# The last chunk's second layer in blocks of 128 tokens, tokens on the partitions

## The diff under test

The last chunk's base and adapter products take the tokens as the stationary operand and the weights as the moving one (512 columns), so that h stands with 128 tokens on the partitions and 512 features along the free axis. The token maximum is then a reduction along the free axis; the scale and its reciprocal are one column; ScalarE applies the reciprocal and the rounding constant, VectorE clips and makes bf16. Four products with an identity turn the block back, a fifth product of ones with a diagonal of the scales puts each token's scale on all partitions, and the ternary product follows, with the four output tiles of a block in one bank. GpSimd makes the number pattern for the identity at the start and has no reduction left in the last chunk. Output leaves in four stores, one for each block.

The diff, cut to its core:

```diff
-    BLOCKS = (slice(0, 192), slice(192, 384), slice(384, 512))
-    RESULTS = (slice(0, 384), slice(384, 512))
+    BLOCKS = tuple(slice(n * P, (n + 1) * P) for n in range(TOK // P))
...
-        bank_sets = ([acc[0], bank[1], bank[2], bank[3]], [bank[0], acc[1], acc[2], acc[3]])
-        LAST_XA_BANK = 0
-        H_SET = (0, 1, 0)
-        FFN_SET = (1, 1, 0)
-        def h_psum(n, m):
-            return bank_sets[H_SET[n]][m][:, BLOCKS[n]]
-        def ffn_psum(n, m):
-            return bank_sets[FFN_SET[n]][m][:, BLOCKS[n]]
+        XA_LAST = bank[0]
+        ROW_H = (bank[1], bank[2], bank[3], acc[0])
+        TURNED = (acc[1], acc[2], acc[1], acc[2])
+        ROW_FFN = (acc[3], bank[1], bank[2], bank[3])
+        SPREAD = (bank[0], bank[0], bank[0], acc[3])
+        row_amax, row_scale, row_recip = (per_row[:, i, :] for i in range(3))
+        rounded = [h[:, n, :] for n in range(len(BLOCKS))]
+        row_q = [deq[:, n // 2, :].bitcast(BF16)[:, (n % 2) * TOK:(n % 2 + 1) * TOK] for n in range(len(BLOCKS))]
+        diag = [gated[:, 0, blk] for blk in BLOCKS]
+        row_deq = [hid[:, n % 2, :].rearrange("p (m t) -> p m t", m=KD) for n in range(len(BLOCKS))]
...
-            for n, toks in enumerate(RESULTS):
-                for m in range(KD):
-                    sp.wait_ge(out_done, (c + n) * KD + m + 1)
-                    sp.dma_start(out[m * P:(m + 1) * P, c * TOK + toks.start:c * TOK + toks.stop],
-                                 xc[:, m, toks]).then_inc(stored[m], 16)
-            for m in range(KD):
-                sp.wait_ge(stored[m], (c + len(RESULTS)) * 16)
+            out_tiles = out.rearrange("(m p) t -> p m t", p=P)
+            for n, blk in enumerate(BLOCKS):
+                sp.wait_ge(row_out_done, n + 1)
+                sp.dma_start(out_tiles[:, :, c * TOK + blk.start:c * TOK + blk.stop], xc[:, :, blk]
+                             ).then_inc(row_stored, 16)
+            sp.wait_ge(row_stored, len(BLOCKS) * 16)
...
-            blk = BLOCKS[0]
+            def adapter_last(a, x, k, first, last):
+                return pe.matmul(XA_LAST[:], a[:, k, :], x[:, k, :], start=first, stop=last)
+            def row_h(n, k, x, w):
+                pe.matmul(ROW_H[n][:], x[:, k, BLOCKS[n]], w[:, k, :], start=(k == 0 and x is x1_hi and w is w_hi),
+                          stop=False)
+            def row_h_high(n, ks):
+                for k in ks:
+                    row_h(n, k, x1_hi, w_hi)
+                    row_h(n, k, x1_hi, w_lo)
+            def row_h_low(n):
+                for k in range(KD):
+                    row_h(n, k, x1_lo, w_hi)
+            def row_adapt(n):
+                for x, b in ((xa_hi, b_hi), (xa_hi, b_lo), (xa_lo, b_hi)):
+                    mm = pe.matmul(ROW_H[n][:], x[:, BLOCKS[n]], b[:], start=False, stop=x is xa_lo)
+                mm.then_inc(row_h_done, 1)
+            def turn(n):
+                pe.wait_ge(row_q_done, n + 1)
+                for m in range(KD):
+                    mm = pe.matmul(TURNED[n][:, m * P:(m + 1) * P], row_q[n][:, m * P:(m + 1) * P], ident_q[:],
+                                   start=True, stop=True)
+                mm.then_inc(turned, 1)
+            def spread(n):
+                pe.wait_ge(diag_done, n + 1)
+                pe.matmul(SPREAD[n][:, BLOCKS[n]], ones[:], diag[n], start=True, stop=True).then_inc(spread_done, 1)
+            def row_ffn(n):
+                pe.wait_ge(turned_out, n + 1)
+                for m in range(KD):
+                    for k in range(KD):
+                        mm = pe.matmul(ROW_FFN[n][:, m * P:(m + 1) * P], qw[:, k, m * P:(m + 1) * P],
+                                       q[:, k, BLOCKS[n]], start=(k == 0), stop=(k == KD - 1))
+                mm.then_inc(row_ffn_done, 1)
             pe.wait_ge(silu_done, CHUNKS * TILES)
             pe.wait_ge(hid_done, CHUNKS * TILES)
             for k in range(KD):
                 pe.wait_ge(x1_hi_done, c * KD + k + 1)
-                for a in (a_hi, a_lo):
-                    pe.matmul(bank[LAST_XA_BANK][:], a[:, k, :], x1_hi[:, k, :], start=(k == 0 and a is a_hi), stop=False)
-                for m in range(KD):
-                    for w in (w_hi, w_lo):
-                        pe.matmul(h_psum(0, m), w[:, k, m * P:(m + 1) * P], x1_hi[:, k, blk],
-                                  start=(k == 0 and w is w_hi), stop=False)
+                adapter_last(a_hi, x1_hi, k, k == 0, False)
+                adapter_last(a_lo, x1_hi, k, False, False)
+                row_h_high(0, (k,))
             for k in range(KD):
                 pe.wait_ge(x1_lo_done, c * KD + k + 1)
-                mm = pe.matmul(bank[LAST_XA_BANK][:], a_hi[:, k, :], x1_lo[:, k, :], start=False, stop=(k == KD - 1))
+                mm = adapter_last(a_hi, x1_lo, k, False, k == KD - 1)
             mm.then_inc(xa_done, 1)
-            for m in range(KD):
-                for k in range(KD):
-                    pe.matmul(h_psum(0, m), w_hi[:, k, m * P:(m + 1) * P], x1_lo[:, k, blk],
-                              start=False, stop=False)
-            h_base(1, h_psum(1, 1), BLOCKS[1])
-            h_base(2, h_psum(1, 2), BLOCKS[1])
-            for m in range(KD):
-                h_adapt(c, m, h_psum(0, m), BLOCKS[0])
-            h_base(3, h_psum(1, 3), BLOCKS[1])
-            pe.wait_ge(xa_masked, CHUNKS)
-            h_base(0, h_psum(1, 0), BLOCKS[1])
-            for m in range(KD):
-                h_adapt(c, m, h_psum(1, m), BLOCKS[1])
-            for m in range(KD):
-                pe.wait_ge(h_out, c * KD + m + 1)
-                h_base(m, h_psum(2, m), BLOCKS[2])
-            for m in range(KD):
-                h_adapt(c, m, h_psum(2, m), BLOCKS[2])
-            pe.wait_ge(h_out, (c + len(BLOCKS)) * KD)
-            for n, toks in enumerate(BLOCKS):
-                for m in range(KD):
-                    ffn_tile(m, ffn_psum(n, m), toks, 2 * (c + n))
+            row_h_low(0)
+            row_h_high(1, range(KD))
+            pe.wait_ge(xa_hi_done, c + 1)
+            pe.wait_ge(xa_lo_done, c + 1)
+            row_adapt(0)
+            row_h_low(1)
+            row_adapt(1)
+            row_h_high(2, range(KD))
+            turn(0)
+            turn(1)
+            spread(0)
+            spread(1)
+            row_h_low(2)
+            row_adapt(2)
+            row_ffn(0)
+            row_ffn(1)
+            row_h_high(3, range(KD))
+            row_h_low(3)
+            row_adapt(3)
+            turn(2)
+            pe.wait_ge(scale_out, 2)
+            spread(2)
+            row_ffn(2)
+            turn(3)
+            pe.wait_ge(row_deq_done, 1)
+            spread(3)
+            row_ffn(3)
...
             xa_high(CHUNKS - 1)
-            for n, toks in enumerate(BLOCKS):
-                for m in range(KD):
-                    copy_h((CHUNKS - 1 + n) * KD + m + 1, m, h_psum(n, m), toks)
-                if n == 0:
-                    act.wait_ge(x1_lo_done, CHUNKS * KD)
-                    for m in range(KD):
-                        act.activation(xc[:, m, :], xc[:, m, :], ACT.Identity, bias=bs[:, m:m + 1]
-                                       ).then_inc(biased, 1)
+            for m in range(KD):
+                act.wait_ge(x1_lo_done, (CHUNKS - 1) * KD + m + 1)
+                act.activation(xc[:, m, :], xc[:, m, :], ACT.Identity, bias=bs[:, m:m + 1]).then_inc(biased, 1)
+            def round_rows(n):
+                act.wait_ge(row_recip_done, n + 1)
+                act.activation(rounded[n], ROW_H[n][:], ACT.Identity, bias=rounder[:, 0:1],
+                               scale=row_recip[:, n:n + 1]).then_inc(row_rounded, 1)
+            def keep_scale(n):
+                act.wait_ge(spread_done, max(n + 1, 2))
+                act.activation(scale[:, BLOCKS[n]], SPREAD[n][:, BLOCKS[n]], ACT.Copy).then_inc(scale_out, 1)
+            round_rows(0)
+            round_rows(1)
+            keep_scale(0)
+            keep_scale(1)
+            round_rows(2)
+            round_rows(3)
+            keep_scale(2)
+            keep_scale(3)
...
-            def last_deq(n, m, psum, toks):
-                dve.wait_ge(ffn_done, (CHUNKS + n) * KD + m + 1)
-                dve.scalar_tensor_tensor(out=h[:, m, toks], in0=psum, scalar=wsum[:, 2:3],
-                                         in1=scale[:, toks], op0=ALU.mult, op1=ALU.mult).then_inc(deq_done, 1)
+            def row_scales(n):
+                col = slice(n, n + 1)
+                dve.wait_ge(row_h_done, n + 1)
+                dve.tensor_reduce(row_amax[:, col], ROW_H[n][:], AX.X, ALU.max, apply_absolute_value=True
+                                  ).then_inc(row_max_done, 1)
+                dve.wait_ge(row_max_done, n + 1)
+                dve.tensor_scalar(row_scale[:, col], row_amax[:, col], EPS, 1.0 / 127.0, ALU.max, ALU.mult
+                                  ).then_inc(row_scale_done, 1)
+                dve.wait_ge(row_scale_done, n + 1)
```

(87 more changed lines are left out.)

## The computation

```python
H = jnp.einsum('btd,od->bto', x, W)                  # 512 x 512, full precision
xa = jnp.einsum('btd,brd->btr', x, A_b)              # adapter of the batch, rank 16
h = H + jnp.einsum('btr,bor->bto', xa, B_b) * s_b    # the layer's input to quantisation
scale = jnp.maximum(jnp.max(jnp.abs(h), axis=-1, keepdims=True), EPS) / 127.0
q_x = jnp.clip(jnp.round(h / scale), -128.0, 127.0) * scale   # one scale per token
out = x + jnp.einsum('bsi,oi->bso', q_x, q_w) + bias          # q_w: ternary weights times alpha
```

## Baseline

| what | value |
| --- | --- |
| time, median of 3 runs (lowest to highest) | 707.93 us (707.29 to 707.94) |
| the profiled execution's own time | 708.69 us |
| its span in the profile | 706.5 us |
| TensorE busy / VectorE / ScalarE / GpSimd | 683.0 / 378.6 / 202.2 / 23.1 us |
| chain that ended last, TensorE's share | 93% |
| TensorE's wait at the start for the flags that GpSimd reduces | 7.5 us |

### One profiled run, no edit

How to read it: one execution, slowest core, us unless ns; L and a number is a source line. 1 busy time by engine, 2 the same in 40 slices (tenths; PEclk the granted TensorE clock), 3 DMA queues, 4 the chain that set the end, 5 groups by cost and what they waited for, 6 DMA issues and landing times.

```text
span 706.5 us, 8892 instructions
## 1 busy us (share of the span) xinstructions
PE 683.0 (97%) x3237; PEld 559.9 (79%) x3244; DVE 378.6 (54%) x492; ACT 202.2 (29%) x311; POOL 23.1 (3%) x35
## 2 busy tenths in 40 slices
PE   5899999999999999999999999999999999999993
PEld 3688888788887888878888788878888788887793
DVE  3487643845258261763527553483616726185448
ACT  4364322224221241213322142212422124121230
POOL 1110001000010000100001000100001000010010
PEclk9799999999999999999999999999999999999998
DMA  7375100032001220030100310002100200003001
GB/s 248 135 282 175 63 7 0 1 120 67 2 0 45 74 67 0 0 119 3 63 0 0 119 62 5 0 21 98 66 1 0 85 34 2 1 0 120 2 1 60
DMA packets 21419, 37.91 MB, mean 54 GB/s; under 512 B 6642, under 2 KB 7682, under 8 KB 21138
## 3 DMA queue, kind: packets, MB, share of 16 engines
q1 hardware_dynamic: 20834, 36.64, 15.1%
q10 hardware_dynamic: 464, 0.85, 0.4%
q0 software_dynamic: 96, 0.05, 0.1%
HBM read 29.15 MB, written 8.39 MB: 53 GB/s over the span
## 4 chain that ended last, share of the span: by engine, by line
PE 93%; DVE 3%; issue 3%; POOL 1%; ACT 0%; DVEq 0%; POOLq 0%
PE bank L384 46%; PE acc L384 22%; PE bank L423 5%; PE bank L422 5%; PE bank L421 5%; PE bank L348 4%; PE bank L453 3%; DVE per_token L773 1%; DVE per_token L781 1%; DVE h L789 0%; PE bank L594 0%; DVE h L791 0%; DVE xc L926 0%; DVE q L794 0%; PE bank L591 0%
## 5 line engine op out<-in xcount | busy, mean ns | idle before, releaser
L384 PE MATMUL bank<-y_hi,ffn 128*128 128x512 f32 x704 | 277.1, 394 | 8.1 <-POOL flags L953 7.5
L384 PE MATMUL bank<-y_lo,ffn 128*128 128x512 f32 x704 | 275.4, 391 | 0.0
L384 PEld LDWEIGHTS bank<-y_hi,ffn 128*128 128x128 f32 x704 | 133.1, 189 | 37.4 <-issue 9.1
L384 PEld LDWEIGHTS bank<-y_lo,ffn 128*128 128x128 f32 x704 | 133.0, 189 | 27.7
L384 PE MATMUL acc<-hid_hi,ffn 128*128 128x512 f32 x348 | 136.0, 391 | 0.0
L384 PE MATMUL acc<-hid_lo,ffn 128*128 128x512 f32 x348 | 135.4, 389 | 0.0
L732 DVE SCALAR_TENSOR_TENSOR hid<-bank,vecs,gated 128x512 f32<-128x512 f32 x88 | 65.3, 742 | 104.3 <-PE bank L384 104.1
L645 ACT ACTIVATE hid_hi<-hid 128x512 fp32r<-128x512 f32 x88 | 55.6, 632 | 187.1 <-DVE hid L732 184.1
L636 ACT ACTIVATE gated<-bank,vecs 128x512 f32<-128x512 f32 x88 | 60.6, 688 | 140.6 <-PE bank L384 140.5
L738 DVE TENSOR_TENSOR hid_lo<-hid,hid_hi 128x512 fp32r<-128x512 f32 x88 | 60.9, 692 | 65.7 <-ACT hid_hi L645 65.7
L773 DVE TENSOR_REDUCE per_token<-h 128x512 f32<-128x2048 f32 (+2 forms) x10 | 31.0, 3097 | 88.4 <-ACT h L649 88.4
(11 more groups left out here) (121 smaller groups left out, 558.0 us busy)
## 6 DMA issues: line engine op xcount, KB each, us to landing
xr<-x_rows SPq DMA_DIRECT2D x8, 1024.0 KB, 5.2
xc<-x_cols SPq DMA_DIRECT2D x32, 256.0 KB, 3.6
out<-xc SPq DMA_DIRECT2D x28, 256.0 KB, 2.0
xc<-ffn_w SPq DMA_DIRECT2D x4, 768.0 KB, 4.4
w_stage<-ffn_w SPq DMA_DIRECT2D x3, 768.0 KB, 5.8
h<-ffn_w SPq DMA_DIRECT2D x3, 768.0 KB, 4.9
per_token<-qw_t SPq DMA_DIRECT2D x1, 1024.0 KB, 7.4
w_stage<-w_t SPq DMA_DIRECT2D x1, 1024.0 KB, 7.6
```

Source lines behind the costliest of these rows:

```text
L384: mm = pe.matmul(psum, lhs[k][exact], part if exact else part.bitcast(F32), start=first and k == 0 and part is hi[k], stop=last and k == n ...
```

## Measured

Faster: a run takes 1.2% less time than it did.

The kernel after takes 699.27 us (698.4 to 699.52, 4 runs) against 707.76 us (707.29 to 707.94, 4 runs) before: ratio 0.9879, 95% interval 0.9862 to 0.9896, 8.5 us faster.

The account below looks back on a forecast made before the run. TensorE was taken to bound the last stage until the last h near 688.1, then a serial chain mostly on VectorE, 8.7 us; store 2.9, plus 0.4 and 0.2, end the span at 700.3, 6.2 earlier: 701.7 us, range 699.7 to 704.3.

Parts of the forecast that it names:

- a narrow product is bounded by its weight load: TensorE, last chunk: narrow blocks paid 0.11 us for a weight load each time, even at 128 columns.
- The predicted last h: End of TensorE's products in the last stage: the last block's h ready near 688.1 us, against 691 before.
- the 72 wide products: TensorE ahead of the last block's quantisation: 72 products of 512 columns, 16.3 us, replace 12 wide and 180 narrow ones.
- the spreads of the scales: TensorE, between the wide products ahead of the last h: two spreads of scales, 0.6 us.
- the wait for the first quantised block: TensorE, ahead of the last h: waiting for the first quantised blocks, about 0.8 us.
- the 2.4 us predicted: TensorE, ahead of the last h: 8 turns and 32 ternary products at about 0.06 us, 2.4 us.
- a serial chain mostly on VectorE: Behind the last block's h: maximum through results, with TensorE's turn and ternary product and hand-overs, 8.7 us, to 696.8.
- the sum: Whole span: last h, serial chain, store and two small additions end it at 700.3 instead of 706.5, 6.2 us earlier.
- 1.0 us for hand-overs: In the serial chain behind the last h: about 1.0 us added for hand-overs.
- The 0.4 us added to the store: Last store: 0.4 us on top of its 2.9 us, because a whole block leaves at once.
- The 0.2 us for one more pattern on GpSimd at the start: Kernel start: TensorE waits for GpSimd, which has one more pattern to make, 0.2 us.
- The way to a slower kernel that was named: VectorE's 24 full passes: PSUM and turned-layout ones cost 0.37 us more each, unhidden, 8.9 us later, 710.6 us; slower: 0.03.

Follow-up runs that it names:

- the preparation alone: Kernel before plus only GpSimd's number pattern at the start and VectorE's two identities, ones and rounding constant, all unused: 707.01 us, ratio 0.9992.

## Review

### Why the prediction was right on the direction and 2.4 us too high

The main cause first. The last chunk's second layer stands alone at the end; its stage fell from 38.55 to 30.65 us. Before, VectorE set its end: with the per-token maximum, scale, reciprocal and GpSimd reduction left out of the old layout, the kernel took 702.54 us against 707.53 (the median of 19 runs), 5.0 us less, although TensorE's products took as long as ever. With wider products alone in the old layout (two blocks of 256 tokens) it took 706.73 us, only 0.8 us less, although TensorE had the last h 5.7 us earlier. With the new layout but narrow products it took 704.74 us, 2.8 us less: the time behind the last h fell by 4.8 us, but TensorE needed 2.0 us more up to it, as turns and ternary products now stand ahead of it. The new layout with wide products gave 699.27 us, 8.3 us less. So the change works because it takes VectorE's backlog away, with tokens on the partitions making maximum, scale and reciprocal cheap, and at the same time shortens TensorE, which becomes the limit once the backlog is gone (in the new layout narrow products brought the last h 5.0 us later and cost 5.5 us in all); neither wide products alone nor the new layout with narrow ones gives much more than a third of the gain. How much each saving on VectorE is worth was not tested apart. Summed over the 512 tokens, the multiplications by the reciprocal, which the new layout lets ScalarE do, were 3.1 us, the reciprocals shrank by 3.0 us and the maxima by 1.3 us; the diagonals cost 1.1 us.

| kernel | time, us | first product to last h | from there to VectorE's end | store |
| --- | --- | --- | --- | --- |
| before | 707.53 | 23.04 | 12.63 | 2.88 |
| wide products alone | 706.73 | 17.33 | 17.93 | 2.70 |
| no per-token scale | 702.54 | 23.09 | 8.23 | 2.85 |
| new layout, narrow products | 704.74 | 25.05 | 7.84 | 2.76 |
| after | 699.27 | 20.06 | 7.84 | 2.75 |

Point by point:

- That a narrow product is bounded by its weight load, 0.11 us at 192 and at 128 columns, and a wide one costs 0.23 us for 512 columns, was right. For 128 columns the prediction pointed at a row of bf16 products, which take 0.06 us each; the full-precision ones of 128 columns start 0.11 us apart in the trace of before, as those of 192 do:

```profile
684.23 0.28 PE L422 MATMUL acc<-x_lo,w_hi 128*128 128x128 f32 x1
684.34 0.27 PE L423 MATMUL acc<-x_hi,w_lo 128*128 128x128 f32 x1
```

  That it is the weight load that bounds them follows from this, and from weight loads being busy for 22.39 of the 23.04 us up to the last h before. The Trainium skill's page "TensorE: Matmul & The Clock Gate", section "LDWEIGHTS (loading the stationary operand)", gives a weight load as its columns divided by 1.2, in ns, an estimate of 107 ns for 128 columns; the narrow full-precision products' 0.11 us from one to the next agree, the bf16 products' 0.06 us, with as many columns to load, do not.
- The predicted last h was 20.15 us behind the stage's first product, and 20.06 us were measured. That it came so close is in part luck. From start to start, the 72 wide products took 16.9 us against 16.3 predicted, while the spreads of the scales and the wait for the first quantised block took 0.4 and 0.35 us against 0.6 and 0.8; turns and ternary products took the 2.4 us predicted.
- That a serial chain mostly on VectorE follows the last h was right, and its work was sized well: 5.6 us of VectorE, 0.66 of waiting for ScalarE's rounding, and 0.27 for the last part of a turn with 1.16 for the ternary product were measured, against 5.7, 0.65 and 1.4 predicted. The 0.66 is in part luck: the rounding pass took 0.78 us, and while it ran VectorE made the diagonal, which the sum had put in series with it. The term that failed most was 1.0 us for hand-overs, which no row stood behind: only 7.84 - 5.60 - 0.66 - 0.27 - 1.16 = 0.15 us was left for them. The measured waits for another engine run from the end of one pass to the start of the next, so they already hold the passing of the semaphore. That is 0.85 us of the miss.
- The 0.4 us added to the store because a whole block leaves in one transfer, again without a row behind it, was wrong in sign: from VectorE's last pass to the end of the span it took 2.75 us, against 2.88 before. The term was 3.3 us, so 0.55 us of the miss.
- The 0.2 us for one more pattern on GpSimd at the start was not there: with the preparation alone the kernel took 707.01 us, ratio 0.9992 (0.9982 to 1.0001). GpSimd makes the pattern in 0.23 us, and its first flag reduction begins at 19.05 us after and 19.36 us before, so it is not later.
- These make 0.1 + 0.85 + 0.55 + 0.2 = 1.7 of the 2.4 us: the sum made the span 6.2 us shorter, and the stage lost 7.9. A further 0.4 us is the base: the sum was taken from 707.93 us, the median of three runs, where 19 runs of the same kernel gave 707.53 (the four runs beside those of after gave 707.76). About 0.4 us more, which with rounding closes the account, lies outside the spans: the device time exceeds the span by 2.2 to 2.3 us in each of the 19 runs of before and by 1.8 to 1.9 us in each of the four of after. What takes it no trace shows. It is also half of the 0.8 us that wide products alone gained, since there, too, the time exceeds the span by 1.8 to 1.9 us.
- The way to a slower kernel that was named, VectorE's passes over PSUM and the turned layouts costing 0.37 us more each, did not come: reading the turned bank took 0.69 us and the dequantising pass 0.75 us, as other passes over 512 columns here do. It counted 24 full passes; the trace has 20 over 512 columns and four diagonals of 128.

### What to carry to other kernels

When a stage at the end has two engines nearly full, price each alone before crediting one: free the one and see whether the other simply becomes the tail (TensorE 5.7 us earlier bought 0.8 us here). A per-token statistic is cheap when tokens lie on the partitions, one pass and two one-column steps, and the price for each block was four short products and one pass of 0.69 us to turn it back with an identity, and a diagonal on VectorE (0.27 us), a product of ones and a copy on ScalarE (0.28 us) to bring the scales back along the tokens. In a sum of durations, see whether a wait for another engine already holds the hand-over before adding a term for it: here 0.15 us was left where 1.0 had been added.

### What the runs showed of the hardware that was not expected

VectorE's reciprocal grows with its columns far above a plain pass: 1.35 us for 192 columns and 0.95 us for 128, so (1353 - 953) / 64 = 6.25 ns for each further column, and 0.16 us for a single column; the plain pass that makes the scale took 0.25 us for the same 192 columns. With the scale kept once per partition instead of once per column, the reciprocals of 512 tokens went from 3.7 to 0.7 us.

The rise of TensorE's clock after its wait at the start came at moments between 23.5 and 26.4 us of the span in six profiles, while the first products of the first layer began within 20.2 to 20.6 us in all of them. The first hidden tile of that layer came 1.2 us earlier in the profile of after than in that of before, where the clock rose 2.2 us earlier and the first product began 0.3 us earlier. Spans of single profiles therefore say less than the stages that a change touches: here the two profiles differed by 9.9 us of span, of which 7.9 belonged to the stage that was changed, and the medians of all runs' spans, 705.3 and 697.45 us, differed by 7.9.
